# The first two pieces of the experts' weights are loaded from GpSimd's queue instead of SyncE's

## What was changed

Pieces 0 and 1 are no longer issued by SyncE; GpSimd issues them right behind the pack of constants, ahead of its wait for the split queries. SyncE issues piece 2 behind the keys of group 2 and piece 3 behind those of group 3. Their sources, destinations and semaphores are the same.

```diff
             for g in range(1, GROUPS):
                 hi, lo = (k[g * ROWS:(g + 1) * ROWS, :] for k in (khi, klo))
                 stack(sp, kst[:, g, 0:CTX], (hi, lo, hi), k_staged[g][0])
-                load_split(g - 1)
-            for n in range(GROUPS - 1, STAGES):
-                load_split(n)
+                if g > 1:
+                    load_split(g)
...
                         pool.dma_start(packs[1][0][:, 2 * DIM:3 * DIM], io["second"][:, 2 * DIM:3 * DIM]).then_inc(wv0_in, 16)
                         pool.dma_start(packs[2][0][:, :], io["rest"]).then_inc(rest_in, 16)
+                        for n in range(2):
+                            k, c, w = SPLITS[n]
+                            pool.dma_start(split_source(n), io[f"w_split{k}"][:, c:c + w]).then_inc(w_in[n], 16)
```

## The program it belongs to

```python
x = x + tanh(g_xattn[0]) * L0_xattn(layernorm(x), ctx, ctx, ...)       # 16 heads of 8, 256 queries, 1601 keys
x = x + tanh(g_ffn[0])   * L0_ffn(layernorm(x), rw1, ..., w1, b1, w2, b2)  # router of two matmuls, silu experts
x = x + tanh(g_xattn[1]) * L1_xattn(layernorm(x), ctx, ctx, fside, fside, fside, ...)  # 1 head, 3 biases
x = x + tanh(g_ffn[1])   * L1_ffn(layernorm(x), w_gate, W1, b1, W2, b2)  # gelu experts
# an expert: h = act(x @ w1[e] + b1[e]) @ w2[e] + b2[e], weight 128x512 and 512x128, float32
```

## Baseline

| what | value |
| --- | --- |
| median of 3 runs | 180.09 us (179.83 to 180.46) |
| the profiled execution's own time | 179.28 us |
| its span, slowest core (all cores 174.0 to 177.5) | 177.5 us |
| PE busy | 160.2 us, 90% |
| DVE busy | 143.3 us, 81% |
| ACT busy | 115.4 us, 65% |
| POOL busy | 113.5 us, 64% |
| software-driven DMA queue (q0, GpSimd's) | 464 packets, 0.87 MB |
| SyncE's DMA queue (q1) | 4192 packets, 13.09 MB |
| chain that ended last, by engine | PE 65%, DVE 18%, ACT 6%, issue 5%, POOL 2%, DMA 2% |

### One profiled run, no edit

How to read it: one execution, slowest core, us unless ns; L and a number is a source line. 1 busy time by engine, 2 the same in 40 slices (tenths; PEclk the granted TensorE clock), 3 DMA queues, 4 the chain that set the end, 5 groups by cost and what they waited for, 6 DMA issues and landing times.

```text
span 177.5 us, 5511 instructions; the slowest of 8 cores (174.0 to 177.5 us)
## 1 busy us (share of the span) xinstructions
PE 160.2 (90%) x2232; PEld 109.8 (62%) x2232; DVE 143.3 (81%) x357; ACT 115.4 (65%) x251; POOL 113.5 (64%) x103
## 2 busy tenths in 40 slices
PE   7499799999999999899997899795999969989993
PEld 4255154545444545454553798794778569969993
DVE  0568998896989999999939768879887675688994
ACT  3064337888778976698889596586375082958850
POOL 2429209999999999999999457374111104677550
PEclk9969999999999999999999889999999988999999
DMA  5936699996523354230000000000000000000000
GB/s 85 231 114 136 147 326 340 305 305 240 177 52 136 119 181 137 55 111 0 6 0 4 0 4 0 4 4 2 0 4 0 2 0 4 0 4 0 10 9 18
DMA packets 4968, 14.50 MB, mean 82 GB/s; under 512 B 1056, under 2 KB 2160, under 8 KB 4912
## 3 DMA queue, kind: packets, MB, share of 16 engines
q1 hardware_dynamic: 4192, 13.09, 24.0%
q0 software_dynamic: 464, 0.87, 2.5%
q10 hardware_dynamic: 288, 0.20, 0.7%
HBM read 12.40 MB, written 0.13 MB: 71 GB/s over the span
## 4 chain that ended last, share of the span: by engine, by line
PE 65%; DVE 18%; ACT 6%; issue 5%; POOL 2%; DMA 2%; POOLq 0%; DVEq 0%
PE pO L755 13%; PE pA L803 9%; PE pB L741 8%; PE pA L710 8%; PE pB L785 7%; DVE mxp L979 4%; PE pO L846 4%; PE pB L674 3%; DVE probs L1026 2%; PE pA L658 2%; ACT staging L591 2%; DMA first<-in_first 2%; PE pA L834 2%; ACT probs L578 2%; DVE sc L1077 2%
## 5 line engine op out<-in xcount | busy, mean ns | idle before, releaser
L979 DVE TENSOR_REDUCE mxp<-pA 128x1 f32<-128x512 f32 x96 | 59.7, 681 | 4.3 <-PE pA L710 3.3
L578 ACT ACTIVATE probs<-pB 128x1024 f32<-128x1024 f32 (+1 forms) x56 | 53.6, 963 | 11.5 <-PE pB L741 11.0
L591 ACT ACTIVATE staging<-pB,rest 128x128 f32<-128x128 f32 x132 | 36.9, 375 | 15.9 <-PE pB L785 15.9
L509 POOL TENSOR_SCALAR probs<-staging 128x512 f16<-128x512 f32 x33 | 25.2, 767 | 22.9 <-ACT staging L591 20.7
L755 PE MATMUL pO<-probs,vst 128*9 128x128 f32 (+1 forms) x832 | 33.0, 274 | 1.0 <-ACT probs L578 0.7
L803 PE MATMUL pA<-w2hi,probs 128*128 128x128 f16 (+1 forms) x264 | 26.7, 218 | 1.4 <-DVE probs L1026 1.2
L1026 DVE SCALAR_TENSOR_TENSOR probs<-staging,probs 128x512 f16<-128x512 f32 x33 | 25.6, 778 | 2.6 <-POOL probs L509 2.3
L710 PE MATMUL pA<-kst,qst 64*128 64x512 f16 x96 | 23.5, 380 | 2.4 <-DVE mxp L979 2.0
L785 PE MATMUL pB<-y16hi,w1hi 128*128 128x128 f16 x132 | 24.8, 225 | 0.9 <-ACT staging L591 0.9
L755 PEld LDWEIGHTS pO<-probs,vst 128*9 128x9 f32 (+1 forms) x832 | 17.2, 90 | 13.5 <-issue 5.4
L785 PE MATMUL pB<-y16hi,w1lo 128*128 128x128 f16 x132 | 24.8, 225 | 0.0
(11 more groups left out here) (168 smaller groups left out, 258.6 us busy)
## 6 DMA issues: line engine op xcount, KB each, us to landing
staging<-in_w_split SPq DMA_DIRECT2D x9, 768.0 KB, 7.6
sc<-in_side SPq DMA_DIRECT2D x2, 800.5 KB, 15.0
ctxT<-in_ctxT SPq DMA_DIRECT2D x3, 256.0 KB, 5.9
kst<-khi SPq DMA_DIRECT2D x6, 100.1 KB, 6.4
staging<-in_w_split SPq DMA_DIRECT2D x1, 528.0 KB, 5.8
staging<-in_w_split SPq DMA_DIRECT2D x1, 516.0 KB, 4.4
staging<-in_w_split SPq DMA_DIRECT2D x1, 512.0 KB, 3.5
rest<-in_rest POOLq DMA_DIRECT2D x1, 429.5 KB, 5.0
```

What stands on the lines that cost most here:

```text
L509: pool.tensor_scalar(hid16[k][0], hid[k], HID_SCALE[l], 0.0, ALU.mult, ALU.add).then_inc(hid_hi, 1)
L578: act.activation(halves[0], halves[1], ACT.Exp, scale=SIDE_SCALE ** 2 * HD ** -0.5).then_inc(b_done, 1)
L591: last = act.activation(hid[(n - 1) % HIDS][:, cols], bank[:, cols], ACT.Silu if l == 0 else ACT.Gelu, scale=UNSCALE, bias=rb1[:, c:c + 1] ...
L979: v.reduce_max(mxp[i % 2][:, h, c:c + 1], bank[:, 0:CHUNKS[c][1]], axis=AX.X).then_inc(a_done, 1)
```

## A guess before measuring

The prediction took VectorE's maxima of unit 0 to bound the kernel where the change acts. It summed 180.1 + 4 (late queries) - 1 (shorter VectorE operations near 98 us) = 183.1 us, range 180.2 to 186.0.

## On the chip

New time over old: 1.069, so slower.

The changed kernel takes 192.55 us (median of 4, 192.12 to 193.35) against 180.2 us before: a ratio of 1.069, 95% interval 1.064 to 1.073, or 12.3 us more. The profiled execution's slowest core spans 191.0 us (core 2; all cores 184.8 to 191.0) against 177.5.

What follows compares the result with a forecast made beforehand.

Steps and rivals of the forecast that it cites:

- The stacked queries stand on the chain and a late landing goes straight into it; plus 4 us.: At the first product of stacked queries and keys: queries land near 18.5 us instead of 14.6, plus 4 us.
- It comes from the order in GpSimd's queue, and the sharing of the DMA engines alone would cost 1 to 2 us.: In GpSimd's queue, 1.5 MB of weights go ahead of the queries; keys' copies sharing engines cost 1 to 2 us, hidden.
- GpSimd's wait of 7.09 us for the first piece is not on the chain, so that removing it costs nothing.: GpSimd's wait for the first weight piece: off the chain, as experts need the halves only near 100 us; no cost counted.
- The late start moves everything behind it and changes nothing else.: VectorE's maxima of unit 0, from 14.97 us, run back to back; nothing behind has slack to absorb the 4 us.
- Small operations of VectorE near 98 us get shorter, minus 1 us.: Near 98 us: GpSimd's splits end earlier, so VectorE's small operations beside them, one at 0.97 us, would shorten; minus 1 us.

## Afterwards

### Why the prediction was right in direction and wrong in size

The prediction was 183.1 us, with 180.2 to 186.0 as its range; measured were 192.55. The main cause of the measured outcome is one that it did not have: with their weights loaded early, GpSimd's splits (the conversion of each weight piece to fp16 halves) no longer wait until 26.3 us but start at about 25 us, just when VectorE, delayed by 6.8 us, makes its constants, and three small VectorE operations then each last until the GpSimd operation beside them ends. The seven operations take 6.4 us instead of 1.2, TensorE stands idle for 6.2 us meanwhile and then runs at the lower clock until 41 us. Holding the first split back until the constants were made, with the loads left as early, brought 192.55 down to 184.07 us: some 8 of the 12.3 us (7.8 when each is taken against the kernel before that ran beside it).

Point by point:

- *The stacked queries stand on the chain and a late landing goes straight into it; plus 4 us.* Right in size: as the median of the cores the first product of keys and queries came at 18.5 us instead of 14.3. The reason given for it did not hold, as the next point shows, so that the size was partly luck.
- *It comes from the order in GpSimd's queue, and the sharing of the DMA engines alone would cost 1 to 2 us.* Wrong. With the pieces issued from ScalarE's queue about as early and the first split held, the time was 184.42 us against 184.07 with GpSimd's queue, and the first product came at 17.2 to 19.2 us. In the changed kernel a copy of 32 KB on SyncE's queue, which held no weights then, took 7.8 us instead of 1.8. The delay goes with the bytes in flight beside the copies: with the split held, one piece early gave 1.6 us of delay, two gave 3.7. The Trainium skill ("DMA: Bandwidth & Descriptors", section "Queues, rings and completion order") says that each DMA engine takes turns between the queues, a packet at a time; small copies that are late in a queue that holds no weights agree with it.
- *GpSimd's wait of 7.09 us for the first piece is not on the chain, so that removing it costs nothing.* This is the step that failed. The wait was off the chain, but it kept GpSimd out of VectorE's way. Before, the constants were done at 19.2 us and the first split began at 26.3; after, they began at 24.8 and the split at 25.0. The step put this at nothing, although the sum counts the same effect at another place, where small VectorE operations near 98 us are long beside GpSimd's splits. Here it cost 5.2 us of VectorE's time and, with the idle TensorE and its clock, some 8 us.
- *The late start moves everything behind it and changes nothing else.* Wrong too. In the 5.8 us hole TensorE did nothing, and the granted clock was 0.50 (1.2 GHz) from 18 to 24 us; with the split held and 50 matmuls without use filling the hole it stayed at 1.00, and the maxima of the first attention unit took 9.54 instead of 11.1 us. After the second hole it was 0.50 again from 28 to 40 us. The first costs about 1.5 us. The second costs about 2 us by an estimate: those maxima took 18.5 us after the change and 11.1 with the split held (medians of the cores), and of the 7.4 us between them 5.4 are the constants (6.4 against 1.1 us).
- *Small operations of VectorE near 98 us get shorter, minus 1 us.* They did get shorter on the slowest cores: the one of 0.97 us took 0.16, and the three silu operations of layer 0's router took 1.8 us instead of 4.5, now that GpSimd is done by then. But nothing came back. Another operation of the same stretch (the first tile's y) took 2.20 us instead of 0.91 beside GpSimd, and from the end of the first unit's maxima to ScalarE's silu table load, which holds all of these, the cores took 75.5 us against 75.4 before (medians); from there to the end, 75.9 against 75.8.

The Trainium skill ("SBUF — State Buffer", section "Who interferes with whom") has the rule for the collision: VectorE and GpSimd share one pair of ports, and a VectorE operation in a two-port mode, or with two inputs in SBUF while GpSimd reads there, blocks until the GpSimd operation that came first has finished. This case's traces agree: the CAST from SBUF to SBUF took 3.14 us beside a GpSimd operation of 3.09 us and 0.23 us with the split held, and VectorE's reductions from PSUM were not held: four beside GpSimd's split took 2.47 us after the change, and five in the kernel before, while GpSimd only issued DMAs, took 3.13, which is 0.62 and 0.63 us each.

Core 0 of the changed kernel is a control inside one execution. There GpSimd was at another place in its split: the CAST met an operation of 1.47 us, not the one of 3.09, and took 1.51 us. The constants took 3.6 us instead of 6.4 to 6.5, and that core's span was 184.8 us where the other seven had 187.0 to 191.0. Two cores of the kernel with the pieces on ScalarE's queue show the same: there the CAST took 1.52 us, and they spanned 183.3 and 181.9 us where the other six had 186.5 to 189.1.

### What to carry to other kernels

A wait that is off the critical path can still hold an engine out of another one's way: before removing it, look up what that engine will do in the time it gains, and which short operations of its neighbour on the chain will then stand beside its long ones. An early bulk load is priced by its bytes beside the small copies that the chain waits for; another queue didn't save it here. A hole of 5 to 6 us in TensorE's work cost more than its length, here 1.5 to 2 us more, as the clock was lower behind it. And when two slowest cores are compared stretch by stretch, look at the other cores too: 1.5 us of such a difference was one core's clock and not the change.

### What the runs showed of the hardware that was not expected

- Beside GpSimd's weight splits a VectorE operation on 128x1 elements took 1.40 us instead of 0.16, and a CAST of 128x128 took 3.14 instead of 0.23, each ending within 0.1 us of GpSimd's operation. GpSimd's own operations were not slowed: 1.46 to 1.47 and 3.09 us beside them, 1.47 and 3.13 before.
- The three operations of 0.14 us on 128x1 from 26.35 to 26.5 us fell between two GpSimd operations (26.42 to 26.50 us) or into their edges and weren't held.
- Two loads of 768 KB beside them stretched copies of 32 KB from about 2 us to 3 to 8 us, in GpSimd's queue and in SyncE's, whether the weights were in GpSimd's or in ScalarE's.
